# Routed experts on gathered tiles: rows go by indirect DMA to tiles of 128 rows with register-picked weights

## The edit

In the token-attention phase, after that phase's own loads, the sync queue writes a pattern row (zeros, and a place number that is out of bounds) over a buffer of 449 x 128 rows of 130 floats (520 bytes) in HBM. In the experts phase the 2 shared experts are still computed densely, with plain float32 products in place of three float32r ones, and two groups (8 batches) form a set for the routing. Each row is normalized, written twice with its place and its gate value behind it, and sent by indirect DMA from GpSimd to a place in the region of each of its two experts (64 such DMAs of 128 rows). Counts per expert give a table of 78 tiles, each with a source row and an expert. For every tile the sync queue loads 128 rows at a register's address, TensorE transposes them and uses weights picked by a register, and GpSimd sends the result to its place by an indirect DMA (78 of them) that leaves out rows out of bounds. When all have landed, both results of each row are loaded back and added to the running output, which is then stored. The lead-in that split the weights into high and low parts is gone. The loops over groups and tiles are unrolled.

```diff
+ROUTED_TILES = 78
+ROW = D + 2
+NO_PLACE = 65535
+FILLS = 8
...
 (attention_phase, sync, after its loads)
+                sp.wait_ge(no_row_ok, 2)
+                places = K["rows_d"].rearrange("(n p) c -> p n c", p=S)
+                tiles = E_ROUTED * B + 1
+                for n in range(FILLS):
+                    low, high = tiles * n // FILLS, tiles * (n + 1) // FILLS
+                    sp.dma_start(places[:, low:high, :], K["no_row"][:, :].unsqueeze(1).to_broadcast([S, high - low, ROW])).then_inc(K["rows_filled"], 16)
...
 (experts_phase)
+    SB = 2 * GB
+    NSET = B // SB
+    RING = 6
...
 (sync)
+                sp.wait_ge(table_ok, 2)
+                sp.wait_ge(sent, 16 * 2 * B)
+                for t in range(ROUTED_TILES):
+                    if t >= RING:
+                        sp.wait_ge(y_sent[t % RING], 16 * (t // RING))
+                    row = sp.value_load(tile_src[0:1, t:t + 1], min_val=0, max_val=E_ROUTED * B * S)
+                    sp.dma_start(xt[t % RING], rows_d[bass.ds(row, S), :]).then_inc(xt_in[t % RING], 16)
+                for k in range(RING):
+                    sp.wait_ge(y_sent[k], 16 * len(range(k, ROUTED_TILES, RING)))
+                for g in range(NG):
+                    for k in range(2):
+                        sp.dma_start(back[:, g, k, :, :], y_d[(k * B + g * GB) * S:(k * B + (g + 1) * GB) * S, :]
+                                     .rearrange("(b p) d -> p b d", p=S)).then_inc(back_in[g], 16)
...
 (gpsimd)
+                def send(s, bs):
+                    for b in bs:
+                        for k in range(2):
+                            pool.indirect_dma_start(rows_d[:, :], bass.IndirectOffsetOnAxis(index[:, s * SB + b, k:k + 1], 0),
+                                                    rows[s][:, b, k, :], None).then_inc(sent, 16)
...
+                for t in range(ROUTED_TILES):
+                    pool.wait_ge(y_ok, t + 1)
+                    pool.indirect_dma_start(y_d[:, :], bass.IndirectOffsetOnAxis(xt[t % RING][:, D:D + 1].bitcast(u32), 0),
+                                            y_out[t % RING], None, bounds_check=2 * B * S - 1, oob_is_err=False)\
+                        .then_inc(y_sent[t % RING], 16)
...
 (tensor)
+                def up(g, e):
...
+                        mm = pe.matmul(PS[:, 2 * e + h, :], w1[:, E_ROUTED + e, h * 128:(h + 1) * 128], hT[g % 2][:, :], start=True, stop=True)
...
+                for i in range(ROUTED_TILES + 3):
+                    if i % RING == 0 and i < ROUTED_TILES:
+                        _, found = nc.values_load_multi_w_load_instructions(tile_w[0:1, i:i + RING], engines=(mybir.EngineType.PE,),
+                                                                            min_val=0, max_val=E_ROUTED - 1)
+                        expert |= dict(zip(range(i, i + RING), found))
+                    if i < ROUTED_TILES:
+                        turn_tile(i)        # 128x128 transpose
+                    if 0 <= i - 1 < ROUTED_TILES:
+                        up_tile(i - 1)      # 128x256 product, weights w1[:, register, :]
+                    if 0 <= i - 2 < ROUTED_TILES:
+                        turn_hidden(i - 2)  # two 128x128 transposes
+                    if i >= 3:
+                        down_tile(i - 3)    # two 128x128 products, weights w2[:, register, h, :]
...
 (scalar, per tile: copy of the transposed rows 128x128, Silu 128x256; vector, per tile: copy 128x256, product with the gate 128x128)
...
 (vector, at the end)
+                for g in range(NG):
+                    part = x3_tok[:, g * GB:(g + 1) * GB, :]
+                    dve.wait_ge(back_in[g], 32)
+                    for k in range(2):
+                        dve.tensor_tensor(part, part, back[:, g, k, :, :], ALU.add).then_inc(sum_ok, 1)
...
```

More of the change, by code:

```diff
@@ L601, in attention_phase @@
         loaded, filled, cut, made, x_loaded = signals.take_all("loaded filled cut made x_loaded")
+        no_row_ok = signals.take("no_row_ok")
         with nc.Block() as block:
@@ L1852, in experts_phase @@
[L1852 to L1857, removed]
@@ L1864, in experts_phase @@
[L1864 to L1867, removed]
+        rms_wT, w_outT, router = sb("rms_wT", [D, NE]), sb("w_outT", [128, NH, D]), sb("router", [D, E_ROUTED])
+        z = [spare[:, k * NH * GT:(k + 1) * NH * GT].rearrange("p (h t) -> p h t", h=NH) for k in range(2)]
@@ new lines, in experts_phase @@
+        act_out = [spare[:, (2 + e) * NHID * GT:(3 + e) * NHID * GT].rearrange("p (h t) -> p h t", h=NHID) for e in range(2)]
+        x4, x4T, hT = ([sb(f"{n}{k}", shape) for k in range(2)] for n, shape in (("x4", [S, GB, D]), ("x4T", [D, GT]), ("hT", [D, GT])))
+        junk = sb("junk", [S, GB, D])
+        rows = [sb(f"rows{s}", [S, SB, 2, ROW]) for s in range(NSET)]
+        ms, meps, rrms = sb("ms", [S, B]), sb("meps", [S, B]), sb("rrms", [S, B])
+        minus_half, rank, e_base = sb("minus_half5", [S, GB]), sb("rank", [S, E_ROUTED]), sb("e_base", [S, E_ROUTED])
@@ new lines, in experts_phase @@
+        rank_i, e_base_i, place = sb("rank_i", [S, E_ROUTED], i32), sb("e_base_i", [S, E_ROUTED], i32), sb("place", [S, B, 2], u32)
+        below, ones, e_upto = sb("below", [S, S]), sb("ones5", [S, S]), sb("e_upto", [1, E_ROUTED, E_ROUTED])
+        tile_i, tile = sb("tile_i", [1, ROUTED_TILES], i32), sb("tile", [1, ROUTED_TILES])
+        lmax, gsum, ginv, top1, top2, pick, msum, msum_eps, minv = (
+            sb(n, [S, SB]) for n in ("lmax", "gsum", "ginv", "top1", "top2", "pick", "msum", "msum_eps", "minv"))
@@ new lines, in experts_phase @@
+        shifted, gexp, g_all, same, ranked, first, rest, second, both, spot = (
+            sb(n, [S, SB, E_ROUTED]) for n in ("shifted", "gexp", "g_all", "same", "ranked", "first", "rest", "second", "both", "spot"))
+        chosen, chosen_new = sb("chosen", [S, E_ROUTED]), sb("chosen_new", [S, E_ROUTED])
+        picked, index = sb("picked", [S, SB, 2]), sb("index", [S, B, 2], u32)
+        tiles_i, tiles_s, tiles, ends = sb("tiles_i", [1, E_ROUTED], i32), sb("tiles_s", [1, E_ROUTED], i32), sb("tiles", [1, E_ROUTED]), sb("ends", [1, E_ROUTED])
@@ new lines, in experts_phase, with part @@
+        upto = sb("upto", [1, E_ROUTED, E_ROUTED])
+        past, past_tiles = sb("past", [1, ROUTED_TILES, E_ROUTED]), sb("past_tiles", [1, ROUTED_TILES, E_ROUTED])
+        tile_e, tile_base, tile_at, tile_row = (sb(n, [1, ROUTED_TILES]) for n in ("tile_e", "tile_base", "tile_at", "tile_row"))
+        tile_w, tile_src = sb("tile_w", [1, ROUTED_TILES], i32), sb("tile_src", [1, ROUTED_TILES], i32)
+        at = 0
+        def part(n):
+            nonlocal at
+            at += n
+            return yT[:, 0, at - n:at]
@@ new lines, in experts_phase @@
+        xt = [part(ROW) for _ in range(RING)]
+        y_out = [part(D) for _ in range(RING)]
+        xtT, act_tok, act_tokT = [part(S) for _ in range(2)], [part(HIDDEN) for _ in range(2)], [part(HIDDEN) for _ in range(2)]
+        back = gateT[:, :, :].rearrange("p h t -> p (h t)").rearrange("p (g k b d) -> p g k b d", g=NG, k=2, b=GB)
+        (small_loaded, shared_loaded, w1_loaded, w2_loaded, memsets, cuts, consts, consts_f, scaled) = signals.take_all(
+            "small_loaded shared_loaded w1_loaded w2_loaded memsets cuts consts consts_f scaled")
@@ L1868, in experts_phase @@
+        xt_in, y_sent = signals.take_all("xt_in y_sent", RING)
+        (xtT_raw, xtT_ok, hid_raw, hid_ok, hidT_raw, hidT_ok, y_raw, y_ok) = signals.take_all(
+            "xtT_raw xtT_ok hid_raw hid_ok hidT_raw hidT_ok y_raw y_ok")
+        back_in = signals.take("back_in", NG)
+        sum_ok, stored = signals.take_all("sum_ok stored")
+        shared = slice(E_ROUTED, NE)
+        routed = slice(0, E_ROUTED)
         with nc.Block() as block:
@@ L1870, in _ @@
             def _(sp):
[L1871 to L1880, removed]
+                sp.dma_start(w_outT[:, :, :], a["w_outT"].rearrange("(h p) d -> p h d", p=128)).then_inc(small_loaded, 16)
@@ new lines, in _ @@
+                sp.dma_start(router[:, :], a["router"]).then_inc(small_loaded, 16)
+                sp.dma_start(rms_wT[:, :], a["rms_wT"]).then_inc(shared_loaded, 16)
+                sp.dma_start(w1[:, shared, :], a["w1"][E_ROUTED:NE].rearrange("e d f -> d e f")).then_inc(shared_loaded, 16)
+                for e in range(E_ROUTED, NE):
+                    sp.dma_start(w2[:, e, :, :], a["w2"][e].rearrange("(h p) d -> p h d", p=128)).then_inc(shared_loaded, 16)
+                sp.dma_start(w1[:, routed, :], a["w1"][0:E_ROUTED].rearrange("e d f -> d e f")).then_inc(w1_loaded, 16)
@@ L1882, in _ @@
+                sp.wait_ge(stored, 16 * NG)
             @block.gpsimd
             def _(pool):
[L1884 to L1895, removed]
-                    pool.wait_ge(meps_ok, g + 1)
[L1897 to L1901, removed]
+                pool.memset(minus_half[:, :], -0.5).then_inc(memsets, 1)
@@ new lines, in _ @@
```

(270 more changed lines are left out.)

269 lines of the change are left out of this document (127 added, 142 removed).

## The program it belongs to

```python
D_MODEL, HIDDEN, E_ROUTED, E_SHARED, TOP_K = 128, 256, 14, 2, 2
def _ffn(xn, rw, W1, W2):
    ms = jnp.mean(xn * xn, axis=-1, keepdims=True)
    h = xn * jax.lax.rsqrt(ms + RMS_EPS) * rw
    return jax.nn.silu(h @ W1) @ W2
xf = x.reshape(N, D)                                   # N = 4096
gates = jax.nn.softmax(xf @ router_w, axis=-1)
top_v, top_i = jax.lax.top_k(gates, TOP_K)
masked = jnp.zeros_like(gates).at[jnp.arange(N)[:, None], top_i].set(top_v)
masked = masked / (masked.sum(axis=-1, keepdims=True) + EPS)
routed = jax.vmap(lambda rw_, W1_, W2_: _ffn(xf, rw_, W1_, W2_))(rms_w, w1, w2)
routed_out = jnp.einsum('end,ne->nd', routed, masked)  # 12 of 14 gates of a row are zero
shared = jax.vmap(lambda rw_, W1_, W2_: _ffn(xf, rw_, W1_, W2_))(rms_w_s, w1_s, w2_s).sum(0)
out = x_before + routed_out + shared
```

## Baseline

| what | us |
|---|---|
| median of 3 runs | 2021.47 (2018.76 to 2027.67) |
| the profiled execution: its time, its span | 2018.96, 2017.2 |
| PE busy over the span | 1681.7 (83%) |
| DVE busy | 1322.3 (66%) |
| ACT busy | 815.9 (40%) |
| POOL busy | 658.4 (33%) |

### One profiled run, no edit

One profiled execution on the slowest core, in us unless ns is written; L12 is line 12 of the kernel. 1 busy time (PEld: TensorE's weight loads), 2 busy tenths in 40 slices (PEclk: granted clock), 3 DMA queues, 4 the chain that ended last, 5 costly groups with the idle time before them and its releaser, 6 DMA issues. The chain is left out here.

```text
span 2017.2 us, 35046 instructions
## 1 busy us (share of the span) xinstructions
PE 1681.7 (83%) x11646; PEld 1297.6 (64%) x11646; DVE 1322.3 (66%) x3587; ACT 815.9 (40%) x2325; POOL 658.4 (33%) x794
## 2 busy tenths in 40 slices
PE   4777878777599999896788289999994999999999
PEld 3666656666366666664566155555553888888898
DVE  4767868587388888873676378999884434434443
ACT  1444434343377777773333212112212433344342
POOL 1423423243122222211343489999960000000000
PEclk8999989899799999997677589999996999999999
DMA  4000000000200000000010321211102000000000
GB/s 155 1 0 0 0 0 0 0 0 0 63 2 2 0 0 0 0 0 13 24 37 25 74 62 44 65 45 44 44 0 86 1 5 5 5 5 5 5 5 6
DMA packets 34835, 41.96 MB, mean 21 GB/s; under 512 B 10721, under 2 KB 29154, under 8 KB 32482
## 3 DMA queue, kind: packets, MB, share of 16 engines
q1 hardware_dynamic: 34786, 41.33, 7.8%
HBM read 34.24 MB, written 7.08 MB: 20 GB/s over the span
## 5 line engine op out<-in xcount | busy, mean ns | idle before, releaser
L2085 DVE SCALAR_TENSOR_TENSOR total<-PS,gate_now,total 128x128 f32<-128x128 f32 x416 | 117.2, 344 | 231.9 <-PE PS L1946 231.9
L1946 PEld LDWEIGHTS PS<-w,act_out 128*128 128x128 f32 x2048 | 246.5, 192 | 10.4 <-ACT act_out L1993 1.2
L1730 PE MATMUL PS<-x3T,c_diag 128*64 128x256 f32 x1024 | 249.7, 387 | 0.0
L1946 PE MATMUL PS<-w,act_out 128*128 128x128 f32 x2048 | 247.9, 275 | 0.0
L1993 ACT ACTIVATE act_out<-PS 128x1024 f32<-128x1024 f32 x128 | 131.2, 1025 | 271.0 <-PE PS L1937 270.5
L1811 DVE SCALAR_TENSOR_TENSOR grown<-x3T,decay_now,PS 128x256 f32<-128x256 f32 x512 | 212.0, 476 | 42.2 <-PE PS L1715 30.3
L427 POOL TENSOR_TENSOR scored<-lifted,is_type 128x512 f32<-128x512 f32 x64 | 81.4, 1272 | 319.4 <-ACT lifted L357 319.4
L1730 PEld LDWEIGHTS PS<-x3T,c_diag 128*64 128x64 f32 x1024 | 130.5, 137 | 78.2 <-issue 1.2
L1644 POOL TENSOR_TENSOR bd_diag<-bd_part,same_batch 128x512 fp32r<-128x512 f32 x128 | 160.2, 1286 | 1.3
L918 ACT ACTIVATE weight<-PS,head_nmax 128x128 f32<-128x128 f32 x512 | 144.8, 383 | 18.4 <-DVE head_nmax L1051 18.4
L1897 POOL TENSOR_TENSOR rrms<-meps,minus_half 128x4 f32<-128x4 f32 x8 | 8.1, 1008 | 393.5 <-DVE meps L2038 393.5
(11 more groups left out here) (303 smaller groups left out, 3779.0 us busy)
## 6 DMA issues: line engine op xcount, KB each, us to landing
x_in<-xn_d SPq DMA_DIRECT2D x64, 256.0 KB, 4.1
xn_d<-xn SPq DMA_DIRECT2D x16, 256.0 KB, 2.2
xT<-in_xT SPq DMA_DIRECT2D x1, 2048.0 KB, 9.0
mask<-in_mask SPq DMA_DIRECT2D x1, 2048.0 KB, 18.1
w<-in_w SPq DMA_DIRECT2D x1, 2048.0 KB, 8.3
out<-cond_tok SPq DMA_DIRECT2D x8, 256.0 KB, 2.3
bd_in<-bd_d SPq DMA_DIRECT2D x64, 16.0 KB, 3.8
w_qtT<-in_w_qtT SPq DMA_DIRECT2D x1, 256.0 KB
```

The lines of the kernel that those rows point to most:

```text
L1730: mm = pe.matmul(PS[0:WIDE, 4 + 2 * k + g // 2, (g % 2) * DI:(g % 2 + 1) * DI], c_diag[k][:, at:at + WIDE], state[j % RING][:, g, :], star ...
L1946: mm = pe.matmul(PS[:, 4 + e % 2, b * D:(b + 1) * D], act_out[e % 2][:, h, b * S:(b + 1) * S], w2[:, e, h, :], start=(h == 0), stop=(h == ...
L2085: ins = dve.scalar_tensor_tensor(out=total[e % 2][:, b, :], in0=PS[:, 4 + e % 2, b * D:(b + 1) * D], scalar=gate_now[:, b, e:e + 1], in1=p ...
```

## Timing with the edit

Slower: a run takes 2.8% more time than it did.

The changed kernel took 2081.10 us (median of 4 runs, 2075.95 to 2087.85), beside 2024.57 us for the kernel before on the same chip (4 runs): a ratio of 1.0283, 95% interval 1.0239 to 1.0326. It is slower by 2.8%; 1975 us had been forecast.

What follows compares the result with a forecast made beforehand. Experts phase taken as TensorE-bound before, latency-bound in its tiles after: from 1525 us, lead-in 25, dense part 130, sends 25, tiles 230, then the return, to about 1975 us; 8 in 10 between 1880 and 2085.

Steps and rivals of the forecast that it cites:

- The 30 MB fill lies under token attention, which hardly uses DMA: Token attention: the buffer fill is hidden there, taking 258 us of some 350 at 116 GB/s.
- that slower case: Experts phase: one indirect DMA holds GpSimd 3.5 us, not 1; sends 224 us, tiles 273, end near 2090; slower overall 0.30.
- 180 us up to the first tile: Experts phase, 1525 to 1705 us: lead-in 25, dense part with routing 130, last sends, landing and tile table 25.
- 230 us for the tiles: Experts phase: 78 tiles at about 2.8 us each, with the filling of the pipeline, ending at 1935 us.
- 40 us for the return: End of experts phase: 4.2 MB loaded back in 36 us, partly overlapped with adds, and a last store; about 1975.
- TensorE won't set the pace: Tiles: TensorE needs 1.7 us a tile at full clock, but holding ring slots makes it about 2.8 us.
- The forecast's round of 8.5 us: Tile ring: load 3.8 us, VectorE, GpSimd descriptors about 1, store 2.3, beside three pipeline iterations: 6P = 3P + 8.5.

## Review

### Why the prediction was wrong

The main cause of the slower kernel is the fill of the 30 MB buffer, at the place where it was issued: the sync queue was busy for 133.7 us in issuing its eight DMAs, the block's barrier waited for that, and token attention started at 654.7 us instead of 519.3. With the same DMAs issued behind the barrier, and nothing else changed, the kernel took 0.970 of the time before instead of 1.028 (1966.16 us beside 2031.22). The fill alone, put into the kernel before at the same place, made that slower by 138 us.

- "The 30 MB fill lies under token attention, which hardly uses DMA": this step failed. It asked only whether the DMA engines were free, and not how long the engine that issues the DMAs stays occupied, nor what waits for that engine. The kernel is in blocks, the fill stood in the first, short one, and its end is a barrier. The term was put at 0 and measured +132.1 us. The length of the transfer itself was not at fault: 258 us had been forecast, and some 159 were measured from first issue to last landing.
- A slower kernel was forecast only by indirect DMAs that hold GpSimd for 3.5 us. They held it for 1.0 us (64 sends of 1047 ns, 78 stores of 983 ns on average), as the forecast itself had taken from GpSimd's operation on 128x4 elements. So that the measured 2081 us lie near the 2090 us of that slower case, and inside the stated range, is chance: the mechanism was another.
- The experts phase was forecast from 1525 to 1975 us, 450 us; it took 416.9 us, where before it took 489.8. Its terms: 180 us up to the first tile, measured 169; 230 us for the tiles, measured 224; 40 us for the return, measured 24, since this stretch moved 262 GB/s, loads and last stores together, instead of the 116 GB/s that had been taken from the mask's load. Without the 132 us the profiled execution would have ended near 1949 us (2081.1 - 132.1).
- "TensorE won't set the pace" of the tiles: right. 2.8 us a tile had been worked out from one round trip of a slot (a buffer for one tile's rows) for three tiles, and 2.77 us were measured (213.6 us between the first and the last of 78 stores). That the number is so close is in part luck. The forecast's round of 8.5 us took 3.8 us for the load, where the median was 1.8, and had no time for TensorE's own pass over a tile (1.6 us in a round followed through the trace) nor for the sync queue between a store and the next load (0.7 us). With 10 slots instead of 6, on top of the moved fill, a tile took 1.84 us with the same work, and the kernel 1892.63 us instead of 1966.16. So of what fourteen dense experts gave back, 73.5 us more were lost in a ring too short for its latency.

The fill's traffic by itself costs little. With the fill running beside it, attention took 436.7 us instead of 423.6 in the changed kernel. In the two profiled executions the earlier start of 135.9 us, less these 13.1 and with 5.1 us less in what follows, makes 127.9 us; by the medians moving the fill brought some 118 us, and that difference isn't explained.

The Trainium skill, "Perfetto Trace Analysis", section "DMA Instruction — HWDGE (DVE, Sync)", says that the window of a DMA instruction in the profile ends when the issuing sequencer is free again, and that the transfer itself is outside of it. The trace agrees: the last fill's window ended near 654.3 us, and it landed near 679. The same section says that the DMA engines may begin before all descriptors are generated, above all if more are generated than fit in the buffer; the issue windows, 4.9 us for the first of the eight and 18.5 us for the median at the same size, are in keeping with that.

The section "What “DMA-bound” means" of the same page of the Trainium skill calls a window of solid DMA issue descriptor generation and not data movement. Here the trace differs: with an eighth as many runs for the same bytes, the median window fell from 18.5 to 9.6 us and not to an eighth, and it matched the rate of the transfer (3640 KB / 9.6 us = 387 GB/s, where the DMA engines moved 364 GB/s over the stretch).

### What to carry to other kernels

A large DMA has two costs: the DMA engines' time, and the time in which the engine that issues it can do nothing else. Before a transfer is called hidden, look up what waits for the issuing engine, a barrier at the end of a block above all, and issue background transfers where that engine has nothing else to do. In a ring of slots count the slots that really overlap: with an in-order engine that waits for a new load before it finishes older tiles, the stages between the two are taken off the ring.

### What the runs showed of the hardware

- The issue of a large DMA behind others on the sync queue kept the pace of the transfer: 18.5 us for 3640 KB in rows of 520 bytes, 9.6 us in runs of 4160 bytes, and 4.9 and 1.6 us for the shortest of the eight. Even a 65 KB DMA behind them took 10.12 us to issue. Which room is used up stays open. Once the last large issue had ended, DMAs ran on for some 25 us in both kernels, at 170 and 354 GB/s: by estimate 4.3 MB or 8,200 rows in the one and 8.9 MB or 2,100 runs in the other, so neither a fixed number of bytes nor one of runs fits.
- Runs of 4160 bytes were filled at 364 GB/s over the whole stretch (520 to 594 us), rows of 520 bytes at 207 GB/s (521 to 654 us).
- An indirect DMA of 128 rows from GpSimd held it for 1.0 us, at a spacing of 1.26 us when they came one behind the other (in the sends), and landed after 2.3 us.
